# Second layer of a two-layer macaron block: expert tiles right behind phase one, routing and shared feed-forward beside the tiles, a denser chain, less pacing of indirect transfers

**Trace summary.** One profiled execution on the slowest core, in us unless ns is written; L12 is line 12 of the kernel. 1 busy time (PEld: TensorE's weight loads), 2 busy tenths in 40 slices (PEclk: granted clock), 3 DMA queues, 4 the chain that ended last, 5 costly groups with the idle time before them and its releaser, 6 DMA issues.

```text
span 1825.5 us, 22204 instructions
## 1 busy us (share of the span) xinstructions
PE 1465.1 (80%) x7192; PEld 1215.4 (67%) x7192; DVE 942.5 (52%) x1988; ACT 615.4 (34%) x1069; POOL 455.9 (25%) x451
## 2 busy tenths in 40 slices
PE   4998889888888899997599988888188888386850
PEld 3877667677666687786579976677176677275740
DVE  4757566565576565655434445544155544144333
ACT  1334544534434533432134433333033233032220
POOL 7700000000000010016364044103735102635136
PEclk7999899899899999999599999989698989689875
DMA  5590000000000000036257565223265313265544
GB/s 169 189 323 25 1 0 0 0 0 0 0 0 0 0 17 1 1 116 244 92 170 246 182 202 156 76 70 110 98 199 168 95 57 120 92 193 185 156 142 118
DMA packets 117207, 183.18 MB, mean 100 GB/s; under 512 B 12990, under 2 KB 99262, under 8 KB 115648
## 3 DMA queue, kind: packets, MB, share of 16 engines
q1 hardware_dynamic: 98368, 130.63, 22.2%
q0 software_dynamic: 18752, 51.42, 8.9%
HBM read 112.78 MB, written 90.18 MB: 111 GB/s over the span
## 4 chain that ended last, share of the span: by engine, by line
PE 49%; DMA 18%; DVE 16%; issue 10%; ACT 5%; POOL 2%; SPq 0%; DVEq 0%; ACTq 0%; POOLq 0%
PE ps L571 17%; DMA G<-yd,slot_of 11%; DMA xd<-xnt,slot_of 6%; PE ps L641 6%; PE ps L935 6%; PE ps L943 4%; PE ps L913 2%; PE ps L707 2%; PE ps L584 2%; DVE XT L1918 1%; POOL G L540 1%; PE ps L980 1%; DVE HL L1569 1%; PE ps L797 1%; PE ps L923 1%
## 5 line engine op out<-in xcount | busy, mean ns | idle before, releaser
L571 PE MATMUL ps<-XN,W 128*128 (+1 forms) x1488 | 366.4, 397 | 13.5 <-DVE XN L1598 11.6
L571 PEld LDWEIGHTS ps<-XN,W 128*128 128x128 f32 x1488 | 283.3, 191 | 76.9 <-DVE XN L1598 13.3
L527 POOL DMA_INDIRECT xd<-xnt,slot_of x192 | 187.9, 978 | 485.3 <-DVE slot_of L1824 387.4
L540 POOL DMA_INDIRECT G<-yd,slot_of x192 | 185.1, 964 | 304.4 <-DVE XT L1918 128.6
L935 PE MATMUL ps<-WE,xT 128*128 x1280 | 259.6, 350 | 0.0
L935 PEld LDWEIGHTS ps<-WE,xT 128*128 128x128 f32 x1280 | 226.1, 207 | 1.3 <-issue 0.2
L943 PE MATMUL ps<-WE,hT 96*128 x640 | 174.9, 397 | 32.0 <-ACT hT L1313 31.9
L1924 DVE TENSOR_TENSOR hid<-hid,ps 128x192 f32<-128x192 f32 x160 | 56.3, 352 | 261.1 <-ACT hid L1317 260.8
L641 PE MATMUL ps<-HL,W 128*128 128x512 f32 x672 | 184.4, 415 | 0.6 <-DVE HL L1569 0.3
L1307 ACT ACTIVATE xT<-ps 128x512 f32<-128x512 f32 x160 | 95.3, 596 | 264.9 <-PE ps L913 264.7
L512 POOL TENSOR_SCALAR W<-stage 128x768 fp32r<-128x768 f32 (+2 forms) x29 | 25.8, 888 | 572.4 <-DMA stage<-wsh 562.3
(11 more groups left out here) (231 smaller groups left out, 1847.7 us busy)
## 6 DMA issues: line engine op xcount, KB each, us to landing
xd_in<-xd SPq DMA_DIRECT2D x160, 256.0 KB, 2.9
yd<-yo SPq DMA_DIRECT2D x160, 256.0 KB, 2.2
WE<-w SPq DMA_DIRECT2D x8, 1280.0 KB, 6.3
stage<-w SPq DMA_DIRECT2D x14, 384.0 KB, 2.9
stage<-wa SPq DMA_DIRECT2D x13, 256.0 KB, 2.5
xd<-xnt,slot_of POOLq DMA_INDIRECT x192, 2.4
G<-yd,slot_of POOLq DMA_INDIRECT x192, 2.9
x_raw<-x_in SPq DMA_DIRECT2D x1, 2048.0 KB, 8.3
```

The costliest lines, as they stand in the source:

```text
L527: nc.gpsimd.indirect_dma_start(xd[s][:, :], bass.IndirectOffsetOnAxis(ap=slot_of[:, s, t, k:k + 1], axis=0), xnt[:, s, t, :], None).then_i ...
L540: nc.gpsimd.indirect_dma_start(G[:, n % G_RING, :], None, yd[j][:, :], bass.IndirectOffsetOnAxis(ap=slot_of[:, s, t, k:k + 1], axis=0)).th ...
L571: last = mm(dst, l, r, start=(n == 0), stop=(n == len(passes) - 1))
```

**Timings so far.**

| | before |
|---|---|
| median of 3 runs | 1837.18 us (1823.21 to 1842.08) |
| profiled execution | 1827.35 us, span 1825.5 us |
| TensorE busy | 1465.1 us, 80% |
| VectorE busy | 942.5 us, 52% |
| ScalarE busy | 615.4 us, 34% |
| GpSimd busy | 455.9 us, 25% |
| chain that ended last | TensorE 49%, DMA 18%, VectorE 16%, issue 10%, ScalarE 5%, GpSimd 2% |
| of it, gathers `G<-yd` and scatters `xd<-xnt` | 11% and 6% |

**Reference program.**

```python
x = x + 0.5 * L0_ffn(layernorm(x));  x = x + L0_attn(layernorm(x));  x = x + 0.5 * L0_ffn(layernorm(x))
x = x + 0.5 * L1_ffn(layernorm(x))
x = x + L1_attn(layernorm(x))
x = x + 0.5 * L1_ffn(layernorm(x))

def L1_ffn(x):                       # 32 experts of width 96, 6 per token, and a shared one of width 192
    scores = sigmoid(x @ gate_w)
    topk_w, topk_i = top_k(scores, 6)
    combine = one_hot-weighted sum of topk_w / sum(topk_w)
    routed = sum over experts of (silu(x @ wg[e]) * (x @ wu[e])) @ wd[e] * combine[:, e]
    return routed + (silu(x @ sg) * (x @ su)) @ sd

def L1_attn(X):
    Q, K, V = split(X @ W_in.T + b_in); Q, K = rope(Q), rope(K)
    A = sum over all tokens of (K / |K|) * V
    return (A * Q) @ W_out.T + b_out
```

**Change tried.** Only orders, waits and PSUM banks change; the operations stay. (1) Behind phase one only the shared feed-forward of j = 0, the norm and the gate logits of stream 1 are left ahead of pair 0; top-k, ranks, slots and expert map of j = 1 are cut into pieces and stand beside pairs 0 to 8, the shared feed-forward of j = 1 beside pairs 14 to 22. VectorE has the weights of j = 0 and the statistics of the norm inside the shared feed-forward. (2) The shared feed-forwards of j = 2 and 3 move into the chain, at its steps 31 to 39. (3) The chain's steps move earlier: places from 34 to 30, expert row from 36 to 31; 48 gathers are spread over steps up to 19 in place of 22. (4) Scatters keep at most two in flight for j = 1 alone (before: j = 1 to 3), gathers for j = 2 alone (before: j = 0 to 2).

```diff
-AT = dict(stats0=15, scaled0=16, turn0=17, tile0=18, flush0=22, stats1=22, scaled1=23, turn1=24, rest=25, col=26, out=27,
-          stats=28, scaled=29, turn=30, logits=31, chosen=32, rank=33, slots=33, places=34, row=36)
+AT = dict(stats0=13, scaled0=14, turn0=15, tile0=16, flush0=20, stats1=20, scaled1=21, turn1=22, rest=23, col=24, out=25,
+          scaled=26, turn=27, logits=28, chosen=28, rank=29, slots=29, places=30, row=31, shared=31)
+ROUTE1 = dict(chosen=0, rank=2, bases=3, slots=5, places=7, row=8, weights=10, shared=14)
+GATE_AT, OUT_AT = (0, 1, 4, 5), (3, 7)
 def gathers(i):
-    return min(max((i - 4) * 9 // 4 + 1, 0) + 2 * min(max(i - 17, 0), 4), ST * K1)
+    return min(max((min(i, 15) - 2) * 9 // 4, 0) + 5 * max(i - 15, 0), ST * K1)
...
-                        if j > 0:
+                        if j == 1:
                             pool.wait_ge(scattered[n % IN_FLIGHT], 16 * (n // IN_FLIGHT))
...
-                    if j < 3 and m >= IN_FLIGHT:
+                    if j == 2 and m >= IN_FLIGHT:
                         pool.wait_ge(g_landed[(n - IN_FLIGHT) % G_RING], 16 * ((n - IN_FLIGHT) // G_RING + 1))
...
+            def gate_up(j, n):
+                c, bank = n % SH1, GATE_BANK[j][n]
+                if n == 0:
+                    pe.wait_ge(NM.lo, 2 * FFN_NORM[j] + 2)
...
+                    pe.wait_ge(SH.add, 2 * j)
+                if n == 1 and j > 0:
+                    pe.wait_ge(RT.slots, j + 1)
+                    pe.wait_ge(RT.emap, j + 1)
+                if n >= 2:
+                    pe.wait_ge(SH.prod, 4 * j + n - 1 if j == 0 else 4 * j + 2)
...
-            shared_alone(0, 0)
+            gate_up(0, 0)
+            gate_up(0, 1)
+            gate_up(0, 2)
+            shared_out(0, 0)
+            gate_up(0, 3)
+            shared_out(0, 1)
             norm(1)
-            route(1)
+            logits(1)
 
             def beside(q):
-                if 2 <= q < 8:
-                    shared(1, q - 2)
+                if q == ROUTE1["rank"]:
+                    rank(1)
+                if q == ROUTE1["row"]:
+                    expert_row(1)
+                shared(1, q - ROUTE1["shared"])
                 if q >= PAIRS:
                     chain(0, q - PAIRS)
 
-            tiles(0, 2 * PAIRS, 2, beside)
-            shared_alone(2, 2 * PAIRS)
...
-            tiles(2 * PAIRS, 3 * PAIRS, 6, beside)
-            shared_alone(3, 3 * PAIRS)
-            tiles(3 * PAIRS, 4 * PAIRS, 8, lambda q: None)
+            tiles(0, 2 * PAIRS, beside)
+            tiles(2 * PAIRS, 3 * PAIRS, lambda q: chain(1, q - 2 * PAIRS))
+            tiles(3 * PAIRS, 4 * PAIRS, lambda q: None)
```

More of the change, by code:

```diff
@@ L73 @@
 IN_FLIGHT = 2
-AT = dict(stats0=15, scaled0=16, turn0=17, tile0=18, flush0=22, stats1=22, scaled1=23, turn1=24, rest=25, col=26, out=27,
-          stats=28, scaled=29, turn=30, logits=31, chosen=32, rank=33, slots=33, places=34, row=36)
+AT = dict(stats0=13, scaled0=14, turn0=15, tile0=16, flush0=20, stats1=20, scaled1=21, turn1=22, rest=23, col=24, out=25,
+          scaled=26, turn=27, logits=28, chosen=28, rank=29, slots=29, places=30, row=31, shared=31)
+ROUTE1 = dict(chosen=0, rank=2, bases=3, slots=5, places=7, row=8, weights=10, shared=14)
+GATE_AT, OUT_AT = (0, 1, 4, 5), (3, 7)
+GATE_BANK = [(4, 0, 4, 0), (4, 6, 6, 4), (4, 6, 6, 4), (4, 6, 6, 4)]
+OUT_BANK = [(2, 2), (4, 6), (4, 6), (4, 6)]
 def gathers(i):
-    return min(max((i - 4) * 9 // 4 + 1, 0) + 2 * min(max(i - 17, 0), 4), ST * K1)
+    return min(max((min(i, 15) - 2) * 9 // 4, 0) + 5 * max(i - 15, 0), ST * K1)
 NG = ST * K1
@@ L780, in turn @@
                     pe.wait_ge(NM.lo, 2 * n + q)
+                if n in ATTN_NORM and q == 0:
+                    pe.wait_ge(SH.add, 2 * s + 4)
                 if n in ATTN_NORM and q == 1:
@@ L815, in norm @@
                 turn(n, 1)
[L817 to L894, removed]
@@ new lines, in gate_up @@
+            def gate_up(j, n):
+                c, bank = n % SH1, GATE_BANK[j][n]
+                if n == 0:
+                    pe.wait_ge(NM.lo, 2 * FFN_NORM[j] + 2)
+                    pe.wait_ge(w_ready, SPLIT)
+                    pe.wait_ge(SH.add, 2 * j)
[4 more added lines that the diff above has]
+                    pe.wait_ge(SH.prod, 4 * j + n - 1 if j == 0 else 4 * j + 2)
+                if n == 3 and j > 0:
+                    pe.wait_ge(SH.add, 2 * j + 1)
+                for u in range(2):
+                    terms = [(w, x, k) for w, x in ((0, 0), (1, 0), (0, 1)) for k in range(KD)]
+                    for i, (w, x, k) in enumerate(terms):
+                        last = mm(ps[0:H1, bank + u, :], shared_w(c, w, (2 * u + k) * H1, H1), XHL[:, n // SH1, x, k, :],
+                                  start=(i == 0), stop=(i == len(terms) - 1))
+                last.then_inc(SH.gu, 1)
@@ new lines, in shared_out @@
+            def shared_out(j, q):
+                pe.wait_ge(SH.lo, 4 * j + 2 * q + 2)
+                pe.wait_ge(SH.add, 2 * j + q)
+                for a in range(NT):
+                    terms = [(c, h, w) for h, w in ((0, 0), (0, 1), (1, 0)) for c in range(SH1)]
+                    for i, (c, h, w) in enumerate(terms):
+                        hidden = (SHI, SL)[h][0:H1, c, a * P:(a + 1) * P]
+                        last = mm(ps[:, OUT_BANK[j][q] + a // 2, (a % 2) * D:(a % 2 + 1) * D], hidden, shared_w(c, w, 4 * H1, D)[0:H1],
+                                  start=(i == 0), stop=(i == len(terms) - 1))
+                last.then_inc(SH.down, 1)
@@ L896, in _, with shared @@
+            def shared(j, i):
+                if i in GATE_AT:
+                    gate_up(j, GATE_AT.index(i))
+                if i in OUT_AT:
+                    shared_out(j, OUT_AT.index(i))
             regs = [[pe.alloc_register(f"expert{g}_{i}") for i in range(4)] for g in range(2)]
@@ L904, in next_experts, with tiles @@
                     expert[2 * q + r] = pe.snap(regs[g][r], min_val=0, max_val=(E1 - 1) * EW)
-            def tiles(q0, q1, shared_done, beside):
+            def tiles(q0, q1, beside):
                 def turned(q):
@@ L919, in hturned @@
                     pe.wait_ge(TL.hT, q)
-                    if q == q0:
-                        pe.wait_ge(SH.add, shared_done)
+                    if q == 0:
+                        pe.wait_ge(SH.add, 2)
                     for a in range(2):
@@ L1048, in chain @@
                     expert_row(j)
+                shared(j, i - AT["shared"])
             g0job = lambda n: lambda: head(L0, F0, ("f0", order0), g0, n, n)
@@ L1086, in _ @@
             convert(3)
-            shared_alone(0, 0)
+            gate_up(0, 0)
[4 more added lines that the diff above has]
+            shared_out(0, 1)
             norm(1)
-            route(1)
+            logits(1)
             def beside(q):
-                if 2 <= q < 8:
-                    shared(1, q - 2)
+                if q == ROUTE1["rank"]:
[3 more added lines that the diff above has]
+                shared(1, q - ROUTE1["shared"])
                 if q >= PAIRS:
                     chain(0, q - PAIRS)
-            tiles(0, 2 * PAIRS, 2, beside)
-            shared_alone(2, 2 * PAIRS)
-            def beside(q):
-                chain(1, q - 2 * PAIRS)
-            tiles(2 * PAIRS, 3 * PAIRS, 6, beside)
-            shared_alone(3, 3 * PAIRS)
-            tiles(3 * PAIRS, 4 * PAIRS, 8, lambda q: None)
+            tiles(0, 2 * PAIRS, beside)
+            tiles(2 * PAIRS, 3 * PAIRS, lambda q: chain(1, q - 2 * PAIRS))
+            tiles(3 * PAIRS, 4 * PAIRS, lambda q: None)
         @block.scalar
@@ L1270, in norm, with hidden1 @@
                 norm_hi(n, 1)
-            def gate(j, n):
+            def hidden1(j, n):
                 act.wait_ge(SH.gu, 4 * j + n + 1)
@@ L1275, in gate, with shared @@
                     act.wait_ge(x_ready, 4 * NB)
-                act.wait_ge(SH.down, 2 * j + n // 2)
                 if j >= 2 and n == 0:
                     act.wait_ge(A1.add, 4 * (j - 1))
-                fn(SG[0:H1, n % 2, :], ps[0:H1, 4, :], ACT.Silu).then_inc(SH.silu, 1)
-            def gate_hi(j, n):
+                act.wait_ge(SH.down, 2 * j + n // 2)
+                fn(SG[0:H1, n % 2, :], ps[0:H1, GATE_BANK[j][n], :], ACT.Silu).then_inc(SH.silu, 1)
                 act.wait_ge(SH.prod, 4 * j + n + 1)
                 fn(SHI[0:H1, n % 2, :], SG[0:H1, n % 2, :], ACT.Copy).then_inc(SH.hi, 1)
[L1285 to L1299, removed]
+            def shared(j, i):
+                if i - 1 in GATE_AT:
+                    hidden1(j, GATE_AT.index(i - 1))
             def tiles(q0, q1, beside):
@@ L1347, in chain @@
                 n, j = ATTN_NORM[s] + 1, 2 + s
-                if i == AT["stats0"]:
+                if i == AT["scaled0"]:
                     norm_std(ATTN_NORM[s], 0, 1)
@@ L1355, in chain @@
                     q_hi(s, 0)
-                if i == AT["stats1"]:
+                if i == AT["scaled1"]:
```

(139 more changed lines are left out.)

**Forecast.** TensorE was taken as not always the bound: it idles 83 us together in three 50-us stretches ahead of tile loops. Terms 22 + 22 + 25 - 5 = 64 us off 1837 gave 1773 us, range 1742 to 1812.

**After the run.** Change in run time: -6.1%.

The changed kernel takes 1722.09 us (median of 10 runs, 1715.22 to 1729.3) against 1835.43 us before (median of 10): the ratio is 0.939 with a 95% interval of 0.9361 to 0.9419, so 113 us went where 64 were forecast, and 1722 lies below the range of 1742 to 1812.

A forecast was written before the change was run, and what follows sets the result against it.

The forecast's parts named there:

- TensorE's idle time as a cap: Second and third stretches, ahead of tile loops: TensorE can't gain more than its idle 29 and 33 us; 22 and 25 taken.
- the gathers: In the chain: the unpaced gather ends three tiles sooner, counted as part of the slots' gain of some 12 us.
- three links of the chain: Serial chain ahead of the second and third stretches: gather, attention and routing, scatter all shrink; scatters end some 20 us earlier.
- the scatters: Last link of the chain: unpaced, 48 scatters take about 60 us where they took 70, 10 less.
- the slots: Attention and routing in the chain: slots come four tiles sooner, estimated at some 12 us.
- The shared feed-forward beside the tiles: Shared feed-forward that stood behind the loop: now fills the tiles that run while the scatters end; no size of its own.
- The start of the tiles: First stretch: with routing of j = 1 beside the tiles, about 20 us go, a few more inside shared feed-forward and norm; 22.
- The last loop: Last tile loop: paced gathers stay but are asked for three tiles sooner, so VectorE may hold tiles; 5 us taken back.
- The other side: Crowded tile loads and stores, in-order waits: 90 us lost against 64 gained, ending near 1863 us; slower by over 1%: 0.05.

**Why the prediction was wrong.**

**The main cause of the measured outcome.** The larger part of the gain comes from no longer holding the indirect transfers to two in flight, above all the gathers. Put back alone in the changed kernel, the old pacing cost 74 us (1795.74 against 1722.09); put back for the gathers of the first two routed feed-forwards alone (j = 0 and 1), it cost 48 us (1770.04). Taken off the kernel before alone, it gave 52 us (1782.83 against 1834.42 for the kernel before, measured beside it). The rest of the change, the denser steps and the earlier start of the tiles, gave 41 us with the old pacing (1793.27 against 1834.42); 52 and 41 are less than the 113 of both, so each gains from the other. VectorE runs the tile's steps and the additions of gathered rows in one program order: while it waits for a row, the tiles wait too, and behind the last row wait attention, routing and the scatters that the next loop needs. With two in flight, 48 gathers took 95 to 99 us for stream 0, unpaced with the new steps 64.7 us, and VectorE's wait for rows fell from 34.2 us to 0.5.

**The step that failed: TensorE's idle time as a cap.** The prediction said that TensorE can't gain more than the 29 and 33 us that it idles in one 50-us window ahead of each loop, and took 22 and 25. The window was too narrow. From the first gather to the last scatter of one chain TensorE was busy 202.18 of 270.9 us before, 69 us idle. It idled 18 us beside the gathers and 13 beside attention, all of it ahead of the gap that the 50-us window showed. Here are the three stretches of the kernel before (gathers, attention and routing, scatters; busy us and instructions of TensorE, its weight loads, VectorE, ScalarE and GpSimd, then the granted clock, the DMA share and GB/s):

```profile
1051.50:1150.20 98.70, 80.33 (x433) 67.86 (x431) 51.41 (x120) 30.48 (x68) 46.52 (x48) 0.95 0.57 173
1150.20:1251.50 101.30, 87.94 (x466) 74.41 (x465) 52.09 (x167) 34.56 (x62) 0.05 (x1) 0.90 0.21 67
1251.50:1322.40 70.90, 33.91 (x184) 27.12 (x183) 14.22 (x26) 10.30 (x22) 46.64 (x48) 0.75 0.32 113
```

Busy time isn't a fixed quantity either: the granted clock was 0.95, 0.90 and 0.75 here and 1.00, 0.95 and 0.85 in the changed kernel's pieces. For the same 1083 matmuls in the three stretches the changed kernel's TensorE is busy 191.1 us of 214.3: idle time fell by 45 us, busy time by 11. From first gather to last scatter the two chains gave 56 and 48 us, not 22 and 25.

**The term that was mis-sized: the gathers.** The prediction named the three links of the chain (gathers, attention and routing, scatters) rightly and had the scatters right (10 us less forecast, 7.7 and 5.1 measured). It had the slots (the places that routing computes for the scatters) come four tiles sooner, at some 12 us in all, and counted the unpaced gathers inside that. They are two terms: the denser steps took 14 to 15 us off attention and routing, as they also did with the old pacing (101 to 86 us), and the gathers gave 34.0 and 29.2 us (24.6 and 19.0 with the pacing alone taken off, 3.6 and 3.1 with the steps alone changed). The trace before had the price: VectorE stood 34.2 us there for gathers that had not landed. That wait is in no term of the prediction's sum.

**Number over landing time.** With two in flight a gather lands 3.0 us after its issue in the median, and GpSimd's next issue comes some 0.7 us behind a landing (1086.89 to 1087.62 us in the trace before). These 3.7 us over two make an estimated 1.85 us each; 1.98 us came out (95.3 us for 48). With three in flight it was 1.59 us (76.4), and with up to six, unpaced, 1.35 us (64.7), close to the 1.26 us at which GpSimd issues (0.96 busy and 0.30 between two). The Trainium skill, DMA: Bandwidth & Descriptors, section "Anatomy of one DMA — SWDGE (gpsimd) path", puts a transfer from GpSimd at about 2.0 us, most of it the wait for the write's receipt, and a part by bytes; 128 rows of 1 KB would come to an estimated 2.3 us by its formula. The traces agree for scatters ahead of the tiles (2.4 us, the least and the median) and show 2.7 us and more for gathers; what part of a landing is the receipt, no run here shows. That further transfers overlap most of a landing is measured: unpaced, one gather comes every 1.35 us while each takes 4.0 us to land.

**The shared feed-forward beside the tiles.** The prediction had it fill the tiles that run during the scatters, as part of the gain. With both feed-forwards put back behind their loops the kernel took 1728.37 us, an interval that overlaps the changed kernel's. They had stood in a gap in which TensorE waited for the scatters anyway (36.9 us behind the first of them in the kernel before), and even in the shorter chain they ended 11 and 10 us ahead of the last scatter.

**The start of the tiles.** Forecast 22 us, measured 15.0 from the end of phase one to the first pair. The 21.27 us in which GpSimd waited for the slots held the norm and the gate logits too, and these stay ahead of the tiles: the 48 small matmuls of the logits take 9.6 us at a granted clock of 0.55. Of the wait, only VectorE's routing from 893.85 to 904.2, some 10 us, left the path; some 4 more came out of the shared feed-forward and norm (3.3 us) and the first pair itself (0.9).

**The last loop.** Forecast 5 us worse, measured 6.8 (its two pieces, -2.0 and +8.8), but not shown to come from the denser steps as argued: with the old steps and only the pacing changed, the 40 pairs of that loop took 149.8 us, beside 144.7 before and 151.9 after, and with the new steps and the old pacing 150.8. What makes the difference to 144.7 is open, so that the forecast came near may be luck. The gathers there are still held to two in flight and take 104.3 us.

**The other side.** The forecast's strongest way to a slower kernel, crowding, exists and is small: a gather lands in 4.0 us instead of 3.0, but the tiles beside them run faster, at a granted clock of 1.00 where it was 0.95.

**What to carry to other kernels.**

Where an in-order engine takes in transfers beside other work, look for its wait on the landings and divide the landing time by the number in flight: that gives the least time for each transfer (here 1.5 us with two, 1.98 measured), and a pacing rule of two can cost more than the crowding that it avoids. Follow the serial chain from link to link across the whole loop and price each link from its own wait; the gap where the chain ends shows only a part of the idle time. Before paying for a move that fills tiles with other work, see whether that work already stood in a wait.

**What was not expected of the hardware.**

Pacing did not save transfers from each other in a way that paid: over the gathers of j = 0 the DMA engines were busy 0.79 of the time and moved 239 GB/s unpaced, 0.55 and 168 GB/s with the pacing put back, while the landing time of a gather only went from 3.0 to 4.0 us in the median. And the waits cost twice: with the pacing put back, the granted clock of TensorE over that piece was 0.86, not 1.00, and the matmuls that it did took 208 ns of busy time each on average (80.78 us for 388), not 172 (63.02 us for 367). The mix of shapes is not quite the same in both; of the largest group alone, `ps<-WE,xT`, one took 379 ns and not 327.
